# A low-rank layer: z's mask moved behind its split and onto GpSimd, finish() ordered by operand, and a reordered start

### What is the reference?

```python
inch = x.shape[-1]                                                # 256
r = v.shape[-1]                                                   # 16
z1 = jnp.einsum('bfi,bir->bfr', x, v[:, 0]) / inch
z = jnp.einsum('bfr,bor->bfo', z1, u[:, 0]) / r
y = jnp.einsum('bfi,oi->bfo', x, W) + fc_bias + z + b
return x + jax.nn.gelu(y, approximate=False)
```

### What was edited?

The mask of z is multiplied in after z's split and not before it, by GpSimd and not by VectorE, from a new buffer `z1_full` into `z1_hl`. The copy `z1_sel` becomes a function of its own after the mask. `finish()` does its four matmuls with u's high part first and the four with u's low part and the bias after them, each with its own waits. v is split two groups ahead and not one. The small bias rows of `z1_sel` are written by GpSimd and not by VectorE; `cond_lo` and `fc_hl` are computed by VectorE and not by GpSimd. W's loads are issued by SyncE between those of x's first halves, the fc rows are loaded in two transfers and not four, and main(2) comes before finish(1).

```diff
-            load_piece(0, "x0")
-            load_piece(0, "x1")
+            for c in range(C):
+                load_piece(0, f"x{c}")
+                sp.dma_start(w_raw[:, c, :], wT[:, c, :]).then_inc(w_landed[c], 16)
             load_piece(0, "v")
...
+            sp.wait_ge(fc_hl_ready, 1)
             sp.wait_ge(cond_hi_ready, 1)
             sp.wait_ge(cond_lo_ready, 1)
             for g in range(2):
+                sp.dma_start(f32(u_lo_bias[g][QR + COND_ROWS:QR + BIAS_ROWS, :, :]),
+                             f32(fc_hl[:, :]).unsqueeze(1).to_broadcast([2, NQ, D])).then_inc(fc_rows, 16)
                 load_cond_rows(g)
-            sp.wait_ge(fc_hl_ready, 1)
-            for s in range(2):
-                for q in range(NQ):
-                    sp.dma_start(f32(u_lo_bias[s][QR + COND_ROWS:QR + BIAS_ROWS, q, :]),
-                                 f32(fc_hl[:, :])).then_inc(fc_rows, 16)
-            load_piece(2, "u")
-            for piece in ("x0", "x1", "v", "u"):
+            for piece in ("x0", "x1", "v"):
                 load_piece(3, piece)
+            for g in (2, 3):
+                load_piece(g, "u")
...
+            pool.wait_ge(ones_row, 1)
+            for s in range(2):
+                nc.gpsimd.tensor_copy(
+                    z1_sel[s][QR:QR + BIAS_ROWS, :].rearrange("p (q b f) -> p q b f", q=NQ, f=F),
+                    row4[QR:QR + BIAS_ROWS, :].unsqueeze(1).unsqueeze(3).to_broadcast([BIAS_ROWS, NQ, QB, F])
+                ).then_inc(sel_rows, 1)
+                pool.wait_ge(sel_rows, s + 1)
...
+            def mask_z1(g):
+
+                pool.wait_ge(mask_ready, 1)
+                pool.wait_ge(z1_split, g + 1)
+                if g >= 2:
+                    pool.wait_ge(y_done, g - 1)
+                nc.gpsimd.tensor_tensor(z1_hl[g % 2][:, :], f32(z1_full[g % 2][:, :]),
+                                        mask[:, :, :, :].rearrange("p q b f -> p (q b f)"),
+                                        ALU.mult).then_inc(z1_masked, 1)
...
-            pool.wait_ge(cond_hi_ready, 1)
-            nc.gpsimd.tensor_tensor(cond_lo[:, :], cond_sb[:, :], f32(cond_hi[:, :]),
-                                    ALU.subtract).then_inc(cond_lo_ready, 1)
-            pool.wait_ge(fc_part_ready, 1)
-            nc.gpsimd.tensor_tensor(fc_hl[:, :], fc_sb[:, :], f32(fc_part[:, :]),
-                                    ALU.subtract).then_inc(fc_hl_ready, 1)
             split_v(1)
-            for g in range(2):
-                split_u(g)
+            split_u(0)
+            mask_z1(0)
+            split_v(2)
+            mask_z1(1)
+            split_u(1)
+            split_u(2)
+            split_v(3)
             for g in range(2, G):
-                split_v(g)
-                split_u(g)
+                mask_z1(g)
+                if g + 1 < G:
+                    split_u(g + 1)
+                if g + 2 < G:
+                    split_v(g + 2)
...
+                else:
+                    act.wait_ge(landed[g], 16)
+                if g >= 2:
+                    act.wait_ge(z1_done, g - 1)
...
             def round_z1(g):
+                act.wait_ge(z1_done, g + 1)
+                if g >= 2:
+                    act.wait_ge(z1_masked, g - 1)
+                nc.scalar.copy(z1_full[g % 2][0:QR, :], pz[g % 2][0:QR, :]).then_inc(z1_hi_ready, 1)
+
+            def select_z1(g):
+                act.wait_ge(z1_masked, g + 1)
                 if g >= 2:
                     act.wait_ge(y_done, g - 1)
-                act.wait_ge(z1_masked, g + 1)
-                nc.scalar.copy(z1_hl[g % 2][0:QR, :], pz[g % 2][0:QR, :]).then_inc(z1_hi_ready, 1)
-                act.wait_ge(z1_hi_ready, g + 1)
                 nc.scalar.copy(z1_sel[g % 2][0:QR, :], f32(z1_hl[g % 2][0:QR, :])).then_inc(z1_sel_ready, 1)
...
-            split_x(1)
-            split_v(1)
             act.wait_ge(fc_landed, 16)
             act.wait_ge(fc_keep_ready, 1)
             nc.scalar.mul(fc_part[:, :], fc_sb[:, :], fc_keep[:, 0:1]).then_inc(fc_part_ready, 1)
-            for g in range(2):
-                split_u(g)
+            split_x(1)
+            split_v(1)
+            split_u(0)
             round_z1(0)
+            split_u(1)
+            round_z1(1)
             split_x(2)
             split_v(2)
-            round_z1(1)
+            select_z1(0)
+            split_v(3)
+            split_u(2)
             gelu(0)
-            split_u(2)
+            select_z1(1)
             for g in range(2, G):
+                round_z1(g)
                 if g < LAST:
                     split_x(g + 1)
-                    split_v(g + 1)
-                round_z1(g)
                 gelu(g - 1)
                 if g < LAST:
                     split_u(g + 1)
+                select_z1(g)
+                if g + 2 < G:
+                    split_v(g + 2)
...
-            def mask_z1(g):
-                dve.wait_ge(z1_done, g + 1)
-                nc.vector.tensor_tensor(pz[g % 2][:, :], pz[g % 2][:, :],
-                                        mask[:, :, :, :].rearrange("p q b f -> p (q b f)"),
-                                        ALU.mult).then_inc(z1_masked, 1)
...
-                nc.vector.tensor_tensor(z1_rest[s][QR:P, :], pz[s][0:QR, :], f32(z1_hl[s][0:QR, :]),
+                nc.vector.tensor_tensor(z1_rest[s][QR:P, :], pz[s][0:QR, :], f32(z1_full[s][0:QR, :]),
                                         ALU.subtract).then_inc(z1_rest_ready, 1)
                 dve.wait_ge(z1_rest_ready, g + 1)
-                nc.vector.tensor_tensor(z1_hl[s][QR:P, :], z1_rest[s][QR:P, :], pz[s][QR:P, :],
+                nc.vector.tensor_tensor(z1_full[s][QR:P, :], z1_rest[s][QR:P, :], pz[s][QR:P, :],
                                         ALU.add).then_inc(z1_split, 1)
...
+            dve.wait_ge(cond_hi_ready, 1)
+            nc.vector.tensor_tensor(cond_lo[:, :], cond_sb[:, :], f32(cond_hi[:, :]),
+                                    ALU.subtract).then_inc(cond_lo_ready, 1)
+            dve.wait_ge(fc_part_ready, 1)
+            nc.vector.tensor_tensor(fc_hl[:, :], fc_sb[:, :], f32(fc_part[:, :]),
+                                    ALU.subtract).then_inc(fc_hl_ready, 1)
             split_x(1)
-            dve.wait_ge(mask_ready, 1)
-            mask_z1(0)
-            mask_z1(1)
             split_z1(0)
+            split_z1(1)
             split_x(2)
-            split_z1(1)
-            mask_z1(2)
             add_residual(0)
-            split_x(3)
-            split_z1(2)
-            add_residual(1)
-            for g in range(3, G - 1):
-                mask_z1(g)
+            for g in range(2, G - 1):
+                split_z1(g)
                 split_x(g + 1)
-                split_z1(g)
-                if g < G - 2:
-                    add_residual(g - 1)
-            mask_z1(LAST)
-            add_residual(G - 3)
+                add_residual(g - 1)
             split_z1(LAST)
...
             def finish(g):
-                wait_low_rank(g)
+                wait_low_rank_hi(g)
                 for o in range(C):
                     for q in range(NQ):
-                        last = low_rank(g, o, q, py[g % YBUFS][:, o, q * QN:(q + 1) * QN])
+                        low_rank_hi(g, o, q, py[g % YBUFS][:, o, q * QN:(q + 1) * QN])
+                wait_low_rank_lo(g)
+                for o in range(C):
+                    for q in range(NQ):
+                        last = low_rank_lo(g, o, q, py[g % YBUFS][:, o, q * QN:(q + 1) * QN])
                 last.then_inc(y_done, 1)
...
+            main(2)
             finish(1)
-            for g in range(2, G - 2):
+            ranks(3)
+            finish(2)
+            for g in range(3, G - 2):
                 main(g)
                 ranks(g + 1)
                 finish(g)
...
-            wait_low_rank(LAST)
+            wait_low_rank_hi(LAST)
             for o in range(C):
-                low_rank(LAST, o, 0, last_bank(0, o)).then_inc(y_part_done, 1)
+                low_rank_hi(LAST, o, 0, last_bank(0, o))
+            wait_low_rank_lo(LAST)
+            for o in range(C):
```

More of the change, by code:

```diff
@@ L53, in low_rank_layer @@
         z1_rest = [sb(f"z1_rest{s}", [P, N], F32) for s in range(2)]
+        z1_full = [sb(f"z1_full{s}", [P, N], F32R) for s in range(2)]
         z1_hl = [sb(f"z1_hl{s}", [P, N], F32R) for s in range(2)]
@@ L251, in _ @@
             split_v(0)
-            pool.wait_ge(cond_hi_ready, 1)
-            nc.gpsimd.tensor_tensor(cond_lo[:, :], cond_sb[:, :], f32(cond_hi[:, :]),
-                                    ALU.subtract).then_inc(cond_lo_ready, 1)
-            pool.wait_ge(fc_part_ready, 1)
-            nc.gpsimd.tensor_tensor(fc_hl[:, :], fc_sb[:, :], f32(fc_part[:, :]),
-                                    ALU.subtract).then_inc(fc_hl_ready, 1)
-            split_v(1)
-            for g in range(2):
-                split_u(g)
-            for g in range(2, G):
-                split_v(g)
-                split_u(g)
```

(39 more changed lines are left out.)

### Where does the old version spend its time?

One profiled execution on the slowest core, in us unless ns is written; L12 is line 12 of the kernel. 1 busy time (PEld: TensorE's weight loads), 2 busy tenths in 40 slices (PEclk: granted clock), 3 DMA queues, 4 the chain that ended last, 5 costly groups with the idle time before them and its releaser, 6 DMA issues.

```text
span 90.4 us, 1426 instructions
## 1 busy us (share of the span) xinstructions
PE 80.9 (89%) x473; PEld 70.1 (78%) x473; DVE 77.0 (85%) x99; ACT 66.6 (74%) x107; POOL 41.1 (45%) x48
## 2 busy tenths in 40 slices
PE   5889649699789999999999999999999999999930
PEld 3466548498488989898989898989898989689920
DVE  2299608969899799999999999999999999999940
ACT  2468597085998697979697988979697969769420
POOL 4075999015385566680807162535344443532000
PEclk9999999999999999999999999999999999999999
DMA  1999600389999998989899799899798891411592
GB/s 14 325 324 384 229 7 9 82 283 402 399 368 328 353 319 309 350 320 322 313 286 361 273 316 338 342 295 335 283 330 325 248 374 50 201 38 51 227 356 70
DMA packets 7563, 23.83 MB, mean 264 GB/s; under 512 B 954, under 2 KB 2244, under 8 KB 7556
## 3 DMA queue, kind: packets, MB, share of 16 engines
q1 hardware_dynamic: 7268, 23.48, 73.5%
q10 hardware_dynamic: 288, 0.26, 0.9%
HBM read 15.08 MB, written 8.39 MB: 259 GB/s over the span
## 4 chain that ended last, share of the span: by engine, by line
DVE 57%; PE 15%; DMA 13%; issue 5%; POOL 4%; ACT 2%; SPq 0%; ACTq 0%; DVEq 0%
DVE x_lo L363 17%; DVE raw L368 13%; DMA raw<-packed 13%; PE py L467 8%; DVE z_rest L385 8%; DVE z_hl L388 8%; DVE pz L378 7%; PE pz L458 4%; POOL cond_lo L253 2%; DVE z_sel L408 2%; DVE x_lo L354 2%; PE py L507 2%; PE py L509 2%; ACT x_hi L295 1%; POOL v_hl L239 1%
## 5 line engine op out<-in xcount | busy, mean ns | idle before, releaser
L244 POOL TENSOR_TENSOR u_lo_bias<-raw,u_hi 64x512 fp32r<-64x512 f32 x16 | 20.7, 1294 | 32.3 <-ACT u_hi L302 32.3
L467 PE MATMUL py<-x_hi,w_hi 128*128 128x512 f32 (+1 forms) x68 | 26.4, 394 | 0.9 <-ACT w_hi L274 0.9
L467 PE MATMUL py<-x_lo,w_hi 128*128 128x512 f32 (+1 forms) x68 | 26.0, 388 | 0.0
L467 PE MATMUL py<-x_hi,w_lo 128*128 128x512 f32 (+1 forms) x68 | 25.7, 384 | 0.0
L458 PE MATMUL pz<-x_hi,v_hl 128*128 128x256 f32 x64 | 16.2, 286 | 2.6 <-POOL v_hl L239 2.0
L368 DVE TENSOR_TENSOR raw<-py,raw 128x1024 f32<-128x1024 f32 x14 | 17.1, 1225 | 0.5
L507 PE MATMUL py<-z_hl,u_hi 128*128 128x256 f32 x64 | 16.4, 287 | 1.2 <-issue 0.8
L363 DVE TENSOR_TENSOR x_lo<-raw,x_hi 128x1024 fp32r<-128x1024 f32 x12 | 16.9, 1408 | 0.5 <-ACT x_hi L295 0.5
L315 ACT ACTIVATE py<-py 128x1024 f32<-128x1024 f32 x15 | 15.0, 1002 | 2.9 <-PE py L509 2.9
L239 POOL TENSOR_TENSOR v_hl<-raw,v_hl 128x256 fp32r<-128x256 f32 x16 | 14.6, 913 | 3.5 <-ACT v_hl L279 3.2
L509 PE MATMUL py<-z_sel,u_lo_bias 74*128 74x256 f32 x64 | 16.1, 283 | 0.0
(11 more groups left out here) (39 smaller groups left out, 79.9 us busy)
## 6 DMA issues: line engine op xcount, KB each, us to landing
raw<-packed SPq DMA_DIRECT2D x12, 896.0 KB, 7.3
outT<-raw SPq DMA_DIRECT2D x14, 512.0 KB, 4.5
raw<-packed SPq DMA_DIRECT2D x12, 256.0 KB, 4.1
raw<-packed SPq DMA_DIRECT2D x4, 128.0 KB, 4.3
outT<-raw SPq DMA_DIRECT2D x2, 256.0 KB, 2.5
outT<-raw SPq DMA_DIRECT2D x4, 128.0 KB, 2.4
w_raw<-wT ACTq DMA_DIRECT2D x2, 128.0 KB, 4.0
u_lo_bias<-cond_hi SPq DMA_DIRECT2D x16, 8.0 KB
```

The source lines that it names most:

```text
L244: nc.gpsimd.tensor_tensor(flat(u_lo_bias[g % 2][0:QR, :, :]), u_of(g)[0:QR, :], flat(f32(u_hi[g % 2][0:QR, :, :])), ALU.subtract).then_inc ...
L467: return nc.tensor.matmul(y, w[:, c, o * P:(o + 1) * P], x[g % 2][:, c, cols], start=(c, n) == (0, 0), stop=False, skip_group_check=True)
```

### How long did it take before?

| what | value |
|---|---|
| median of 3 runs | 93.73 us (93.32 to 93.83) |
| profiled execution | 92.64 us, span 90.4 us |
| granted TensorE clock | 0.999 of 2.4 GHz |
| busy PE / DVE / ACT / POOL | 80.9 / 77.0 / 66.6 / 41.1 us |
| DMA | 23.83 MB, mean 264 GB/s |
| chain that ended last, by engine | DVE 57%, PE 15%, DMA 13%, issue 5%, POOL 4% |
| PE waits for v's low part (L239) | 2.0 us, once |
| PE waits ahead of the first finish() | 0.8 us, once |
| DVE mask of z (L378), second step of z's split (L388) | 0.69 us each, 16 times |

### Did it help?

Change in run time: +10.7%.

| | before | after |
|---|---|---|
| median | 93.53 us (92.39 to 93.83, 4 runs) | 103.44 us (102.49 to 104.48, 4 runs) |
| ratio, 95% interval | | 1.107 (1.089 to 1.126) |
| profiled execution / span | 92.64 / 90.4 us | 102.91 / 101.0 us |
| granted TensorE clock, mean | 0.999 | 0.983 |
| busy PE / DVE / ACT / POOL | 80.9 / 77.0 / 66.6 / 41.1 us | 88.1 / 67.9 / 64.7 / 70.1 us |

What follows compares the result with a forecast made beforehand. The prediction took TensorE to bound the kernel before, and a new loop of 5.6 us a turn the changed one: 93.7 + 11.4 (twelve turns) - 3 (start) - 1.3 (first and last turns) = 100.8 us, range 92.5 to 103.5.

Steps and rivals of the forecast that it cites:

- the loop: Steady state, ScalarE, VectorE and GpSimd: rounding z, splitting, masking, selecting, splitting v; 5.39 us, 5.6 with handovers, against 4.65.
- the start: First groups: TensorE's waits of 2.0 us for v's second part and 0.8 before the first finish() give back about 3 us.
- the held mask: GpSimd's mask in each turn: 1.29 us by itself, but meeting x_lo it ends 2.42 us after z's split.
- the bound: Steady state of the kernel before: TensorE, full for 9.29 us over two groups, 4.65 us a group.
- the 0.69 us of mask taken from VectorE: Steady state, VectorE: its 4.5 us a group run beside TensorE, so taking this masking away saves nothing there.
- The turn: One group's pass through the new loop in steady state: 5.6 us, 0.95 us more than before.
- the handovers: Between the engines in each turn of the new loop: 0.2 us added to 5.39 us.
- Twelve turns: Steady part of the kernel: 0.95 us lost in each turn, 11.4 us in all.
- The last term: First and last turns: 1.3 us not paid, through the lead from the start and no further v to split; an estimate.

### Why was the prediction right on the loop and wrong on the start?

**The main cause was the one named.** The prediction said that the mask on GpSimd would meet VectorE's subtraction for x's low part (x_lo), be held by it, and so close a loop on ScalarE longer than TensorE's time for a group. That happened: of the 10.6 us by which the profiled span grew, 9.1 lie in the twelve turns after the third group. GpSimd's mask follows z's split, and so does VectorE's x_lo of the next group. The two meet, the mask takes 2.27 us where it takes 1.29 alone, and ScalarE selects z, splits v and rounds the next z only after it. That loop lasts 5.28 us, while TensorE needs 4.66. With x_lo cut to 32 columns the mask fell to 1.29 us, the turn to 4.66 and the kernel from 103.4 to 93.7 us (one run). In a kernel of 100.2 us with a mended start, ScalarE's v split was moved out of the gap between selection and rounding: the mask stayed at 2.27 us, the turn fell by that gap, from 5.29 to 4.99 us, and the kernel to 97.5 us. Those two runs show both halves of the cause: the held mask, and the chain on ScalarE that waits for it.

The Trainium skill, SBUF — State Buffer, section "SBUF: two separate sides", says that VectorE with two SBUF inputs and a GpSimd instruction that reads SBUF take a shared pair of ports as an exclusive lock, whoever starts first keeping it for the whole instruction. The trace agrees: the mask, 0.10 us later than x_lo, ended 1.15 us after x_lo's end, 0.14 short of a full mask of its own.

**TensorE was the bound before.** The prediction took TensorE, full in its window at 4.65 us a group, for the bound, although the chain of waits gave 57% to VectorE; it gave the 0.69 us of mask taken from VectorE no worth. The conclusion held, but a full window doesn't show it: the changed kernel is recorded as full too, over 10.56 us with the same 58 matmuls. What shows it is this: VectorE's busy time fell from 77.0 to 67.9 us and the kernel became slower, and with x_lo cut as well VectorE was down to 55.5 us, and the turn was still 4.66 us.

**The turn was a little too long.** The forecast was 5.6 us a turn, 0.95 over the old one. From start to start the trace gives rounding 0.61, z's split 1.41, the mask with its wait 2.40, a handover 0.03, selection 0.53 and v's split 0.30: 5.28. Selection and v's split are recorded as 0.62 and 0.40 long, but the next instruction of ScalarE starts about 0.1 us before each ends, so adding the durations counted 0.2 us twice; the handovers took 0.1 us where 0.2 were put in. The mask itself, forecast to end 2.42 us after z's split, ended after 2.40. Twelve turns were forecast at +11.4 us and measured +9.10, of which 0.93 is the first turn's excess over the others: TensorE had waited 3.43 us, and its granted clock was at 0.55 from 27 to 30 us.

**The start was the step that failed.** The prediction had the start give back 3 us; by the third group the changed kernel was 0.71 us behind instead. The first finish() did begin 2.2 us earlier (15.07 against 17.24). Then two things that the prediction had not looked at took it back. First, x_lo of group 2 took 2.92 us for its two passes beside GpSimd's split of v and its mask, and TensorE waited 1.37 us. In the kernel before it took 1.29:

```profile
15.95 1.29 DVE L354 TENSOR_TENSOR x_lo<-raw,x_hi 128x512 fp32r<-128x512 f32 x2
```

Second, v split two groups ahead made ScalarE stand 3.44 us for a load that landed at 18.4 us, with the gelu, a selection and the next rounding queued behind; TensorE waited 3.43 us. With that split and u's of group 2 put behind the rounding that wait was 0.83 us and the kernel took 100.2 us and not 103.4. And even without any of this, with only the new order of loads and small computations at the start put into the old kernel, the gain was 1.4 us (91.7 against 93.1), not 3: of the 2.0 us wait for v's low part 1.5 stayed. What finish()'s new order of matmuls and the earlier main(2) are worth was not tried apart.

**The last term** was 1.3 us taken off for the first and last turns, and it failed too. No lead was left to take anything off at the start. The last turn, without a v to split, was 0.3 us shorter than the others (4.98), but the kernel before had taken only 3.53 us there, since TensorE has fewer matmuls in it: with ScalarE's loop as the bound this didn't help, so the last turn cost 1.45 us more than before, where a usual one cost 0.6. The end came out 0.79 us longer. In the spans, the forecast of +7.1 us met +10.6: 3.7 us too low at the start, 2.1 too low in this term, 2.3 too high in the turns. That the total came as near as it did is in part luck, as the turns' error hid some of the start's. Against the median the forecast of 100.8 us is 2.6 us too low. The median lies at the very edge of the range of 92.5 to 103.5, and 1.107 times the 93.73 us of before is 103.8, just outside.

### What carries over to other kernels?

Before an operation goes from VectorE to GpSimd, look which VectorE instruction starts at the moment that releases it; if that one reads two SBUF tensors, add nearly its whole duration to the moved one (here 1.0 of 1.2 us), and then follow the moved one's result until the chain comes back to where it began. A wait for a load placed early in an in-order engine delays all that is queued behind it, so a split "two groups ahead" needs its load two groups ahead as well. Where an order is changed to break a loop, write down the loop that the new order closes, TensorE's included: with the next z rounded ahead of the selection ScalarE no longer waited for the mask, and the turn grew from 5.28 to 5.63 us, through TensorE's own order.

### What did the runs show of the hardware that was not expected?

- When mask and x_lo started within 0.01 us of each other (the changed kernel with the next z rounded ahead of the selection), x_lo took its usual 1.23 us and the mask 2.38: VectorE went first. These two rows of that kernel show it:

```profile
47.15 1.23 DVE L396 TENSOR_TENSOR x_lo<-raw,x_hi 128x1024 fp32r<-128x1024 f32 x1
47.15 2.38 POOL L261 TENSOR_TENSOR z_hl<-z_full,mask 128x512 fp32r<-128x512 f32 x1 [1.32 <-issue]
```

- Where x_lo came in two passes of 512 columns, the changed kernel at 23.5 us, the mask got in between them: it took 1.71 us, and the second pass was held, 2.36 us for the two against 1.29. These rows of the changed kernel show it:

```profile
23.47 2.36 DVE L385 TENSOR_TENSOR x_lo<-raw,x_hi 128x512 fp32r<-128x512 f32 x2
...
23.58 1.71 POOL L261 TENSOR_TENSOR z_hl<-z_full,mask 128x512 fp32r<-128x512 f32 x1 [1.68 <-issue]
```

- The kernel before had such meetings too, in the other order: GpSimd's split of v was under way first, and x_lo took 1.45 us where it took 1.23 in the changed kernel:

```profile
49.33 0.74 POOL L239 TENSOR_TENSOR v_hl<-raw,v_hl 128x256 fp32r<-128x256 f32 x1
...
49.70 1.45 DVE L363 TENSOR_TENSOR x_lo<-raw,x_hi 128x1024 fp32r<-128x1024 f32 x1
```

- A wait of TensorE of some 3.4 us was followed by the 1.2 GHz level in the changed kernel (0.55 granted from 27 to 30 us), but not in the kernel with the short x_lo, whose wait there was 3.3 us and whose clock was 1.00 throughout. The four runs of the changed kernel had mean clocks of 0.983, 0.950, 0.982 and 0.950 at 102.91, 103.96, 102.49 and 104.48 us, so part of its scatter goes with this clock; what decides it was not tried.
